# A convolution's PSUM row moved within its banks, and the products of a value with itself taken as squares on ACT

## The edit

The row begins 96 columns into a PSUM bank (before: 256), so that a bank's edge falls on column 1440, where block 5 begins. The stretches become 0-416, 416-928, 928-1440, 1440-1952 and 1952-2304; before they were 0-256, 256-768, 768-1280, 1280-1792 and 1792-2304. PE waits for the products of the second part ahead of the third stretch and not of the second. The products with rotation 0 (64 of the 288 columns of a block) are written by ACT as squares from `k_ext`; DVE makes the other rotations.

```diff
--- before.py
+++ after.py
@@ -68,10 +68,13 @@
...
     heads = tiles * TILE_HEADS
     row = LB * PAIR
     half = tiles // 2
-    stretches = [(max(end - 512, 0), end) for end in range(row, 0, -512)]
+    y_base = -PARTS[0][0] * PAIR % 512
+    edges = [0] + list(range(512 - y_base, row, 512)) + [row]
+    stretches = list(zip(edges[:-1], edges[1:]))[::-1]
     with ExitStack() as stack:
         def sb(name, shape, dt):
             return stack.enter_context(nc.sbuf_tensor(name, shape, dt))
@@ -113,7 +116,6 @@
         w2_scale = w_max[:, 0:L // 2].bitcast(BF16)
         mixed = [sb(f"mixed{i}", [P, LB, P], F32) for i in range(2)]
 
-        y_base = -row % 512
         y_ps = psum("y_ps", [P, y_base + row], F32)
         turn_ps = psum("turn_ps", [P, LB, P], F32)
         k_ps = psum("k_ps", [P, LB, CH], F32)
@@ -132,6 +134,7 @@
         x1_stored = [sem("x1_stored0"), sem("x1_stored1")]
         k_copied, kk_ready, hi_ready, lo_ready = sem("k_copied"), sem("kk_ready"), sem("hi_ready"), sem("lo_ready")
         y_ready, products_ready, sums_ready = sem("y_ready"), sem("products_ready"), sem("sums_ready")
+        squares_ready = sem("squares_ready")
         stats_ready, aggr_ready, var_ready, rstd_ready = sem("stats_ready"), sem("aggr_ready"), sem("var_ready"), sem("rstd_ready")
         shift_ready, xn_ready, q_turned, q_ready = sem("shift_ready"), sem("xn_ready"), sem("q_turned"), sem("q_ready")
         back_ready, x1_ready = sem("back_ready"), sem("x1_ready")
@@ -186,6 +189,7 @@
             load_slab(0)
             load_slab(1)
             sp.wait_ge(kk_ready, 1)
+            sp.wait_ge(squares_ready, 1)
             load_k(2)
             for t in range(2, X_SLOTS):
                 load_x(t)
@@ -198,6 +202,7 @@
                     load_slab(h + 1)
                 if h + 3 < heads:
                     sp.wait_ge(kk_ready, h + 2)
+                    sp.wait_ge(squares_ready, h + 2)
                     load_k(h + 3)
                 if h % TILE_HEADS == 1 and t >= 1:
                     store_x1(t - 1)
@@ -233,7 +238,7 @@
                     pe.wait_ge(lo_ready, h + 1)
                     if h >= 1:
                         pe.wait_ge(products_ready, 2 * h - 1)
-                if i == 1 and h >= 1:
+                if i == 2 and h >= 1:
                     pe.wait_ge(products_ready, 2 * h)
                 deepest = (end - 1) // PAIR
                 for d in range(deepest + 1):
@@ -288,7 +293,15 @@
                     act.wait_ge(kk_ready, h)
                 nc.scalar.copy(k_ps[:], k_ext[h % 2][:, :, 0:CH]).then_inc(k_copied, 1)
 
+            def squares(h):
+                act.wait_ge(k_loaded[h % 2], 16 * (h // 2) + 16)
+                if h >= 1:
+                    act.wait_ge(lo_ready, h)
+                    act.wait_ge(hi_ready, h)
+                nc.scalar.activation(kk[:, :, 0:CH], k_ext[h % 2][:, :, 0:CH], ACT.Square).then_inc(squares_ready, 1)
+
             def high_half(h):
+                act.wait_ge(squares_ready, h + 1)
                 act.wait_ge(kk_ready, h + 1)
                 if h >= 2:
                     act.wait_ge(y_ready, 2 * (h - 1))
@@ -317,6 +330,7 @@
             copy_k(0)
             ln_apply(0)
             copy_k(1)
+            squares(0)
             high_half(0)
             take_q(0)
             for h in range(heads):
@@ -324,6 +338,7 @@
                 if h + 2 < heads:
                     copy_k(h + 2)
                 if h + 1 < heads:
+                    squares(h + 1)
                     high_half(h + 1)
                 if t + 1 < tiles:
                     if h % TILE_HEADS == 0:
@@ -354,13 +369,14 @@
                     dve.wait_ge(lo_ready, h)
                 dve.wait_ge(k_copied, h + 1)
                 k = k_ext[h % 2]
-                nc.vector.tensor_tensor(view(kk, 0, [(PAIR, LB), (CH, DIAG), (1, CH)]),
-                                        view(k_ps, 0, [(CH, LB), (0, DIAG), (1, CH)]),
-                                        view(k, 0, [(EXT, LB), (B, DIAG), (1, CH)]), ALU.mult)
+                nc.vector.tensor_tensor(view(kk, CH, [(PAIR, LB), (CH, DIAG - 1), (1, CH)]),
+                                        view(k_ps, 0, [(CH, LB), (0, DIAG - 1), (1, CH)]),
+                                        view(k, B, [(EXT, LB), (B, DIAG - 1), (1, CH)]), ALU.mult)
                 nc.vector.tensor_tensor(kk[:, :, DIAG * CH:PAIR], k_ps[:, :, 0:CH // 2], k[:, :, CH // 2:CH],
                                         ALU.mult).then_inc(kk_ready, 1)
 
             def low_half(h):
+                dve.wait_ge(squares_ready, h + 1)
                 dve.wait_ge(hi_ready, h + 1)
                 nc.vector.tensor_tensor(kk_lo[h % 2][:], kk[:].rearrange("p n c -> p (n c)"), kk_hi[h % 2][:].bitcast(F32),
                                         ALU.subtract).then_inc(lo_ready, 1)
```

## The program it belongs to

```python
def _L0_xattn_ref(k, v, q, ssm_kernel, D, head_dim):        # k = v = ctx, q = layernorm(x), head_dim = 8
    k_ = k.reshape(B, H, head_dim, L); v_ = ...; q_ = ...    # B = 8, H = 64, L = 1024
    kv = jnp.einsum('bhil,bhjl->bijhl', k_, v_)              # all products of two rows of a head
    y = jnp.fft.irfft(jnp.fft.rfft(kv, n=2 * L) * jnp.fft.rfft(ssm_kernel, n=2 * L), n=2 * L)[..., :L]
    out = y + kv * D[None, None, None, :, None]
    out = jnp.einsum('bijhl,bhil->bjhl', out, q_)
...
x = x + jnp.tanh(g_xattn[0]) * _L0_xattn_ref(ctx, ctx, _layernorm(x), L0_xattn_ssm_kernel, L0_xattn_D, 8)
x = x + jnp.tanh(g_ffn[0]) * _L0_ffn_ref(_layernorm(x), ...)   # quantised MLP, 1024 -> 4096 -> 1024
```

## Where the time went without the edit

| | before |
|---|---|
| time, median of 3 runs | 2042.77 us |
| profiled execution, its own time | 2044.45 us |
| its span | 2042.6 us |
| mean granted TensorE clock | 0.977 |
| PE busy | 1930.0 us, 94% |
| DVE busy | 1707.5 us, 84% |
| ACT busy | 771.1 us, 38% |
| POOL busy | 967.7 us, 47% |
| from 100 to 900 us (convolution): PE, DVE, ACT, POOL busy of 800 | 795.9, 704.5, 244.2, 729.6 us |

### Its profile

How to read it: one execution, slowest core, us unless ns; L and a number is a source line. 1 busy time by engine, 2 the same in 40 slices (tenths; PEclk the granted TensorE clock), 3 DMA queues, 4 the chain that set the end, 5 groups by cost and what they waited for, 6 DMA issues and landing times. The chain is left out here.

```text
span 2042.6 us, 29430 instructions
## 1 busy us (share of the span) xinstructions
PE 1930.0 (94%) x11728; PEld 1489.8 (73%) x11776; DVE 1707.5 (84%) x2060; ACT 771.1 (38%) x1028; POOL 967.7 (47%) x1036
## 2 busy tenths in 40 slices
PE   6999999999999999999826599999999999999998
PEld 5888888888788888888725466677776666667763
DVE  6888888888899989989789979888888888888843
ACT  3233332323233233233126444545544444455540
POOL 3888888888899999999912000000000000000000
PEclk9999999999999999999958799999999999999999
DMA  6555555556355555554437401111111111111111
GB/s 220 188 208 197 188 197 196 195 194 214 126 183 173 181 178 174 189 167 169 162 129 278 161 31 53 42 63 63 63 63 63 42 52 63 63 42 53 42 42 73
DMA packets 65769, 264.40 MB, mean 129 GB/s; under 512 B 7712, under 2 KB 7712, under 8 KB 57440
## 3 DMA queue, kind: packets, MB, share of 16 engines
q1 hardware_dynamic: 65632, 262.52, 36.8%
HBM read 219.96 MB, written 42.53 MB: 129 GB/s over the span
## 5 line engine op out<-in xcount | busy, mean ns | idle before, releaser
L242 PE MATMUL y_ps<-kk_hi,slab 128*128 128x512 f32 (+8 forms) x3072 | 872.8, 367 | 7.3 <-DVE lower L385 4.1
L242 PEld LDWEIGHTS y_ps<-kk_hi,slab 128*128 128x128 f32 x3072 | 559.3, 189 | 104.3 <-DVE lower L385 4.4
L242 PE MATMUL y_ps<-kk_lo,slab 128*128 128x512 f32 (+8 forms) x1536 | 563.1, 367 | 0.0
L713 PE MATMUL l_ps<-f_xq_T,w_T 128*128 128x256 bf16 x4096 | 462.1, 276 | 16.1 <-ACT arena L792 13.4
L713 PEld LDWEIGHTS l_ps<-f_xq_T,w_T 128*128 128x128 bf16 x4096 | 405.0, 99 | 70.4 <-ACT arena L792 13.7
L728 PE MATMUL acc_ps<-w_T,arena 128*128 128x512 bf16 x2000 | 444.1, 379 | 2.5
L728 PEld LDWEIGHTS acc_ps<-w_T,arena 128*128 128x128 bf16 x2048 | 199.2, 98 | 231.8
L1058 POOL TENSOR_TENSOR f_rstd<-f_var_eps,f_neg_half 128x1 f32<-128x1 f32 x32 | 23.5, 735 | 716.4 <-DVE f_var_eps L856 716.4
L242 PEld LDWEIGHTS y_ps<-kk_lo,slab 128*128 128x128 f32 x1536 | 290.5, 189 | 47.8
L792 ACT ACTIVATE arena<-l_ps,f_b 128x256 bf16<-128x256 f32 x512 | 214.7, 473 | 221.3 <-PE l_ps L713 215.6
L507 POOL TENSOR_TENSOR lsum<-lower 128x240 f32<-128x240 f32 (+1 forms) x128 | 252.6, 1974 | 72.0 <-DVE lower L385 72.0
(11 more groups left out here) (108 smaller groups left out, 1904.5 us busy)
## 6 DMA issues: line engine op xcount, KB each, us to landing
slab<-taps_scratch SPq DMA_DIRECT2D x128, 512.0 KB, 4.4
arena<-in_w_m SPq DMA_DIRECT2D x32, 1024.0 KB, 6.7
arena<-x_scratch SPq DMA_DIRECT2D x64, 512.0 KB, 4.3
k_ext<-in_ctx_e SPq DMA_DIRECT2D x64, 384.0 KB, 3.1
arena<-in_w SPq DMA_DIRECT2D x24, 1024.0 KB, 7.6
x_tile<-in_x_t SPq DMA_DIRECT2D x32, 512.0 KB, 5.9
x_scratch<-x SPq DMA_DIRECT2D x32, 512.0 KB, 3.9
out_t<-arena SPq DMA_DIRECT2D x32, 512.0 KB, 2.6
```

What stands on the lines that cost most here:

```text
L242: mm = nc.tensor.matmul(y_ps[:, y_base + begin:y_base + end], slab[s][:, half, d * P:(d + 1) * P], kk_part[s][:, begin - d * PAIR:end - d ...
L713: mm = nc.tensor.matmul(l1_ps[bank % L1_BANKS][:, a, :], w1_T[:, k, col:col + P], xq_T[:, k, :], start=(k == 0), stop=(k == L // P - 1))
```

## On the chip

About level: a run takes 0.25% less time than it did.

The changed kernel takes 2038.33 us (median of 18 runs, 2037.72 to 2039.61) where the kernel before, run beside it, takes 2043.13 us (18 runs). The ratio is 0.9975, with a 95% interval of 0.9968 to 0.9982: faster by 4.8 us. In the two profiled executions the spans differ by 6.4 us.

The account below looks back on a forecast made before the run. The prediction took PE to bound the convolution and summed 2042.8 us less 3.5 us for the new cut and 4.0 us for the wait to 2035.3 us. It predicted 2035.5 us, range 2026 to 2045.

Parts of the forecast that it names:

- PE is the limit, so the change is priced on PE: In the convolution PE issues matmuls without a gap and waits for another engine's work on y only once, 4.1 us.
- The new cut gains 0.05 us a head, about 3.5 us in all: PE's matmuls in 64 heads: short pieces lose 0.57 us a head before and 0.52 us after, about 3.5 us gained.
- the floor: Least cost of a short matmul on PE, taken as about 0.12 us however few its columns.
- Nearly all of the 4.1 us wait goes: PE's one wait for DVE's products: y's first part about 2 us sooner, products asked one stretch later; 4.0 us gained.
- The high half comes at the same time, with slack: Off PE's path: DVE's product shrinks some 0.57 us, ACT gains a square of about 0.59 us; high half not later.
- The strongest way to the other side: Fixed 18 ns per matmul: 384 more add 7 us, wait only moves, 2049 us; slower by over 0.2% had 0.12.

## Afterwards

### Why the prediction came out as it did

The forecast was 2035.5 us, 7.3 us faster; the kernel measured 2038.3 us, 4.8 us faster, and 6.4 us faster by the spans of the profiled executions. The direction and the range held, and PE's one wait was rightly seen as a term. That the total came within 3 us is in part luck: the gain of the new cut was put at 3.5 us and came as 0.8, the wait was put at 4.0 us and its removal gave 5.9, and a later start was put at nothing and cost 0.6 us net.

**The main cause.** In one place of the kernel, head 33 of 64, DVE had 8 us of work (the scales of the weights, made once, then the first quantising step) where it has 2.3 us in the heads before. PE waited 4.1 us for DVE's products and then ran 6.0 us at a granted clock of 0.50. Together that cost 7.1 us. In the changed kernel PE waits for these products ahead of the third stretch of a head and not of the second, which the cut at column 1440 makes possible, and about 5.9 of the 7.1 us are gone. With only the wait moved back by one stretch the changed kernel took 2043.4 us, where the kernel before took 2043.6 us beside it: nothing of the gain was left. With only the new cut and the later wait, and all products left on DVE, the kernel took 2037.2 us. With only two operations of DVE reordered, the kernel before took 2038.1 us: the same gain with none of the change.

**"PE is the limit, so the change is priced on PE": held.** Apart from the one wait, PE issues without a gap, and two heads take 30.913 us before and 30.887 us after.

**"The new cut gains 0.05 us a head, about 3.5 us in all": this term failed.** It measured 0.013 us a head (half the difference of two heads), 0.8 us in all. The forecast cut each head's row into 26 pieces where there were 24, priced a column at 0.451 ns and let no piece cost less than 0.12 us. For a piece of 352 columns that gave 0.159 us and 0.160 was measured; with eight such pieces in three products each, where there was one, this alone takes back 0.03 us of the 0.05. And at a floor of 0.11 us, as measured, the old cut's piece of 256 columns (0.115 us by the price of a column) loses nothing to the floor; by my estimate that takes back 0.01 us more. A gain that is the small difference of two sums of 24 and 26 pieces can't be read from a cost known to 1 ns. The floor itself held nearly: a matmul of 64 to 224 columns costs 0.11 us, where 0.12 was assumed. The Trainium skill's page "TensorE: Matmul & The Clock Gate", section "LDWEIGHTS (loading the stationary operand)", gives a weight load as its columns over 1.2 in ns, which makes an estimate of 107 ns for 128 columns. The distance between starts is near that, though the profile draws each load 189 ns long.

**"Nearly all of the 4.1 us wait goes": held, but mis-sized, and for half of the reason given.** The wait was priced as its 4.0 us alone. It is worth 7.1 us, because PE came out of it at half clock and lost 3.0 us more. Against that, 1.2 us came back: 0.2 us at the old place and 1.0 us in the next head, where the low half is now what PE waits for. So the term was 5.9 us. Two reasons were given: the first part of y is complete about 2 us sooner in a head, and PE asks for the products a stretch later. The first is mis-sized, as that part comes 1.1 us sooner, and it does not carry: with the early wait put back into the changed kernel, the products came 0.8 us sooner than in the kernel before, but PE asked for them 1.1 us sooner too, and the wait was 4.4 us. The second carries: the stretch that now lies ahead of the wait gives PE 4.6 us of other work.

**"The high half comes at the same time, with slack": this step failed at the start.** DVE's product became 0.53 us shorter and ACT's square takes 0.63 us, and in the usual head the two nearly cancel. Behind the place of the old wait the slack is gone: there DVE itself stood 0.58 us for the high half. With the squares back on DVE it did not, yet PE lost the same 1.2 us in those two heads. At the start of the kernel nothing hides the square, for the product had been done there before ACT came to the square. The rows of ACT, DVE and PE at the start, first of the kernel before and then of the changed one:

```profile
13.50 2.10 ACT L295 CAST kk_hi<-kk 128x2304 fp32r<-128x2304 f32 x1
...
15.63 2.56 DVE L365 TENSOR_TENSOR kk_lo<-kk,kk_hi 128x2304 fp32r<-128x2304 f32 x1 [3.27 <-ACT kk_hi L295]
...
18.34 0.77 PE L242 MATMUL y_ps<-kk_hi,slab 128*128 128x512 f32 x1 [3.17 <-DVE kk_lo L365]
```

```profile
13.69 0.62 ACT L301 ACTIVATE kk<-k_ext 128x512 f32<-128x512 f32 x1
14.34 2.11 ACT L308 CAST kk_hi<-kk 128x2304 fp32r<-128x2304 f32 x1
...
16.56 2.56 DVE L381 TENSOR_TENSOR kk_lo<-kk,kk_hi 128x2304 fp32r<-128x2304 f32 x1 [4.52 <-ACT kk_hi L308]
...
19.26 0.63 PE L247 MATMUL y_ps<-kk_hi,slab 128*128 128x352 f32 x1 [3.91 <-DVE kk_lo L381]
```

The square delays the first matmul of y by about 0.65 us; the rest of the 0.9 us is a start 0.2 us later in all that precedes it. Some 0.3 us of it came back at once: PE's first matmuls ran at a slow pace (0.43 us for 512 columns, 0.29 us for 352) for 4.6 us before and for 4.1 us after. The squares by themselves gained nothing: alone they took 2044.3 us against 2043.6 us.

**The sum, as the traces have it:** 0.9 us later at the start, 0.3 us less of slow matmuls there, 5.9 us less around the wait, 0.8 us less in the heads: 6.1 us, as at the end of the convolution. The strongest way to the other side was a fixed 18 ns in each of 384 more matmuls, with the wait only moved, and 2049 us (the 2042.8 us and the 7 us make 2049.8). It did not come: a piece of 352 columns costs 13 ns above its 147 ns at 2.4 GHz and one of 512 costs 18, so this extra grows with the columns.

**What stays open.** The medians differ by 4.8 us and the profiled executions by 6.2 us in their own times. The profiled execution of the kernel before (2044.45 us) lies above its median (2043.13 us), and its runs reach from 2042.62 to 2045.31 us; why they spread so was not tried. A longer or shorter stretch at the lower clock behind the wait can be a part of it: such a stretch was 6.0, 5.3 and 4.6 us long in three kernels, which is worth 0.7 us. It is not all, for the changed kernel has no such stretch and its runs still reach from 2037.72 to 2039.61 us.

### What to carry to other kernels

When one engine is busy everywhere, look for the single place where it isn't, and price it with what follows: here 4.1 us of idle cost 7.1 us. Ask what work the late engine does only once, and whether it can be moved or the wait for it taken later; either alone gave the gain. Taking work off an engine that isn't awaited gave nothing, and its replacement at the head of the kernel's start-up chain cost its own length.

### What the runs showed of the hardware

- After an idle stretch of 4.1 to 4.4 us (three kernels) the granted clock was 0.50 and matmuls of 512 columns started 0.43 us apart. Counted from the first matmul after the wait, it stayed low for 6.0 us in the kernel before, 5.3 us with the squares alone and 4.6 us in the changed kernel with the early wait. After idles of 0.8 us and less it stayed at 1.00.
- Matmuls with fp32r operands start 0.231 us apart at 512 columns, 0.160 us at 352 and 0.11 us at 224, each with a weight load of its own between them. Three matmuls of 64 columns start 0.03, 0.11 and 0.11 us before the one behind each, and the matmul of 512 that follows them starts 0.31 us before the next and not 0.23, so they too cost 0.11 us each.
- The first operation on `w_max` (128x2048) took 1.73 us before and 1.31 us when it ran 8 us earlier in DVE's order; the first quantising step took 2.51 us before and 2.27 us when it ran behind the products. Why was not tried.
